# One step of delay for the turned and projected rows in a four-layer sparse graph-attention kernel

### What does this kernel compute?

```python
h = jnp.maximum(_layernorm(x, axis=-1), 0.0)
x = x + _L0_gnn_ref(h, adj, L0_gnn_W, L0_gnn_a)          # 4 heads, Wh = h @ W, elu at the end
h = jnp.maximum(_layernorm(x, axis=-1), 0.0)
x = x + _L1_gnn_ref(h, adj, L1_gnn_W, L1_gnn_a)          # 1 head, h @ W + att @ h
h = jnp.maximum(_layernorm(x, axis=-1), 0.0)
x = x + _L2_gnn_ref(adj, h, weights, biases, phis)       # 4 heads
h = jnp.maximum(_layernorm(x, axis=-1), 0.0)
x = x + _L3_gnn_ref(h, adj, Wq, bq, Wk, bk, Wv, bv)      # 4 heads, scores = q . k / 8
```

### What was edited?

ScalarE's copies of turned and of projected rows come one step later, and so does TensorE's projection: in step n, TensorE turns tile n and projects tile n-1; ScalarE copies the projected rows of tile n-2 and then the turned rows of tile n-1. In steps 30 and 31 the order is the old one; step 30 also makes up for the step in arrears. For tables 1 and 2 there are eight places of 272 numbers for rows to be stored instead of four of 768, and four semaphores for the stores instead of two. Table 3 keeps its four places.

```diff
@@ -26,6 +26,7 @@
 PAY = 2 * D + 8 + SLOTS
 FLOATS = 26000
 LEAD = 4
+ROW = D + 16
 SPARED = 3
 ROOM = 10
 
@@ -476,7 +477,7 @@
         self.logged, self.scaled, self.shifted = sem("logged"), sem("scaled"), sem("shifted")
         self.hidden, self.turned, self.hT_ok = sem("hidden"), sem("turned"), sem("hT")
         self.projected, self.q_proj, self.tabbed = sem("proj"), sem("q_proj"), sem("tabbed")
-        self.tab_out, self.hw_ok = many("tab_out", 2), sem("hw")
+        self.tab_out, self.hw_ok = many("tab_out", 4), sem("hw")
         self.gat, self.own_in = many("gat", 8), many("own", 4)
         self.scored, self.p_ok, self.normal, self.asked = sem("scored"), sem("p"), sem("normal"), sem("asked")
         self.weighed, self.shared, self.spared, self.agg = sem("weighed"), sem("shared"), sem("spared"), sem("agg")
@@ -565,7 +566,7 @@
         return table.rearrange("(t p) d -> p t d", p=P)[:, a:b + 1:b - a, :]
 
     def tab_sem(self, n):
-        return self.tab_out[n // 2 % 2]
+        return self.tab_out[n // 2 % 4]
 
     def units(self, l, n):
 
@@ -577,11 +578,18 @@
 
     def stored(self, l, n):
 
-        return 128 * (l - 1) + (16 if l < 3 else 32) * (n // 4 + 1)
+        return 64 * (l - 1) + (16 if l < 3 else 32) * (n // 8 + 1)
 
     def scores(self, L, n):
         k, H = KS[ORDER[n]] + 1, L.heads
         return [a[:, n % 2, 0:k * H].rearrange("p (k h) -> p k h", h=H) for a in (self.sc, self.pr)]
+
+    def made_row(self, l, n, count=1):
+
+        if l == 3:
+            return self.tb[:, n % 4:n % 4 + count, :]
+        slots = self.tb[:].rearrange("p s w -> p (s w)")[:, 0:8 * ROW].rearrange("p (s w) -> p s w", w=ROW)
+        return slots[:, n % 8:n % 8 + count, :]
 
     def project_bank(self, l, n):
         return (7, 5)[n % 2] if l == 3 else (7, 5, 4, 2)[n % 4]
@@ -674,8 +682,8 @@
 
     def sp_layer(self, e, L):
         if L.n:
-            for j in range(2):
-                e.wait_ge(self.tab_out[j], self.stored(L.n, 30))
+            for j in range(4):
+                e.wait_ge(self.tab_out[j], self.stored(L.n, 24 + 2 * j))
             self.sp_own(e, L, 0)
         if L.n == 0:
             self.sp_sorted(e)
@@ -865,9 +873,9 @@
         st = self.stat[:, 16 * (n % 2):16 * (n % 2) + 16]
         e.wait_ge(self.shifted, T * (l - 1) + n + 1)
         if l == 1:
-            if n >= 4:
-                e.wait_ge(self.tab_sem(n), self.stored(1, n - 4))
-            h = self.tb[:, n % 4, 0:D]
+            if n >= 8:
+                e.wait_ge(self.tab_sem(n), self.stored(1, n - 8))
+            h = self.made_row(1, n)[:, 0, 0:D]
         else:
             e.wait_ge(self.turned, self.units(l, n) - 1)
             h = self.hb[:, n % 2, :]
@@ -885,10 +893,15 @@
     def act_row(self, e, l, n):
 
         H = LAYERS[l].heads
-        tb, o, w = self.tb[:, n % 4, :], self.bank(self.project_bank(l, n)), D + 2 * H if l < 3 else 2 * D
+        tb, o, w = self.made_row(l, n)[:, 0, :], self.bank(self.project_bank(l, n)), D + 2 * H if l < 3 else 2 * D
         e.wait_ge(self.projected, T * l + n + 1)
-        if l > 1:
-            e.wait_ge(self.tab_sem(n), self.stored(l, n - 4) if n >= 4 else self.stored(l - 1, 28 + n))
+        if l == 2:
+            e.wait_ge(self.tab_sem(n), self.stored(2, n - 8) if n >= 8 else self.stored(1, 24 + n))
+        elif l == 3 and n >= 4:
+            e.wait_ge(self.tab_sem(n - 4), self.stored(3, n - 4))
+        elif l == 3 and n == 0:
+            for j in range(4):
+                e.wait_ge(self.tab_out[j], self.stored(2, 24 + 2 * j))
         if l == 1:
             e.activation(tb[:, D:D + 2], o[:, D:D + 2], ACT.Copy).then_inc(self.tabbed)
         elif l == 2:
@@ -899,10 +912,10 @@
             e.activation(tb[:, 0:2 * D], o, ACT.Copy).then_inc(self.tabbed)
         if n % 2:
             e.wait_ge(self.tabbed, T * l + n + 1)
-            e.dma_start(self.pair(self.tab_d[l][0:N, :], n - 1)[:, :, 0:w], self.tb[:, (n - 1) % 4:(n - 1) % 4 + 2, 0:w],
+            e.dma_start(self.pair(self.tab_d[l][0:N, :], n - 1)[:, :, 0:w], self.made_row(l, n - 1, 2)[:, :, 0:w],
                         allow_slow_non_contiguous=True).then_inc(self.tab_sem(n), 16)
             if l == 3:
-                e.dma_start(self.pair(self.q_d, n - 1), self.tb[:, (n - 1) % 4:(n - 1) % 4 + 2, 2 * D:3 * D],
+                e.dma_start(self.pair(self.q_d, n - 1), self.made_row(3, n - 1, 2)[:, :, 2 * D:3 * D],
                             allow_slow_non_contiguous=True).then_inc(self.tab_sem(n), 16)
 
     def act_exp(self, e, L, n):
@@ -968,9 +981,13 @@
                 self.act_below(e, n)
             self.act_scale(e, l, n)
             self.act_hidden(e, l, n)
-            if n:
+            if 1 < n < T - 1:
+                self.act_row(e, l, n - 2)
+            if 0 < n < T - 1:
+                self.act_turned(e, l, n - 1)
+            if n >= T - 2:
                 self.act_row(e, l, n - 1)
-            self.act_turned(e, l, n)
+                self.act_turned(e, l, n)
         if l < 4:
             self.act_row(e, l, T - 1)
 
@@ -1548,7 +1565,10 @@
         if L.n < 3:
             for n in range(T):
                 self.pe_hidden(e, L.n + 1, n)
-                self.pe_project(e, L.n + 1, n)
+                if 0 < n < T - 1:
+                    self.pe_project(e, L.n + 1, n - 1)
+                if n >= T - 2:
+                    self.pe_project(e, L.n + 1, n)
 
 
 def program(nc, x, adj, W0, a0, W1, a1, weights, biases, phis, Wq, bq, Wk, bk, Wv, bv, out):
```

More of the change, by code:

```diff
@@ L1504, in pe_hidden @@
         j = n % 2
-        h = self.tb[:, n % 4, 0:D] if l == 1 else self.hb[:, j, :]
+        h = self.made_row(1, n)[:, 0, 0:D] if l == 1 else self.hb[:, j, :]
         e.wait_ge(self.hidden, T * l + n + 1)
@@ L1607, in _ @@
                 with e.Else():
-                    for j in range(2):
-                        e.wait_ge(s.tab_out[j], s.stored(3, 30))
+                    for j in range(4):
+                        e.wait_ge(s.tab_out[j], s.stored(3, 24 + 2 * j))
                     e.nop().then_inc(halt)
```

### What did one profiled run look like?

The page is one execution under the profiler, slowest core; times in us unless marked ns, Lnnn a source line. Parts: engine busy times, 40 slices in busy tenths (PEclk is TensorE's granted clock), DMA queues, the critical chain, the costliest instruction groups (busy, mean ns, idle before and its releaser), DMA issues.

```text
span 1820.9 us, 11226 instructions
## 1 busy us (share of the span) xinstructions
PE 512.4 (28%) x2092; PEld 264.8 (15%) x2092; DVE 1486.3 (82%) x2358; ACT 526.8 (29%) x2035; POOL 1117.3 (61%) x1201
## 2 busy tenths in 40 slices
PE   4772102321122234313323365255553000000000
PEld 3551101110011112101111122122221000000000
DVE  2879937979999959768988598598884997999997
ACT  3330004422233313212222243133332543233332
POOL 1000167777777367777775477777772777577772
PEclk9675555555555555555555577666666555555555
DMA  9999768554444245454443365555554777577772
GB/s 348 389 393 387 222 234 197 134 119 133 130 130 130 63 141 143 135 122 133 134 129 104 96 171 163 130 156 154 155 147 143 242 224 232 173 233 215 235 232 68
DMA packets 169076, 328.53 MB, mean 180 GB/s; under 512 B 37790, under 2 KB 80807, under 8 KB 169000
## 3 DMA queue, kind: packets, MB, share of 16 engines
q0 software_dynamic: 65920, 197.88, 39.5%
q1 hardware_dynamic: 81320, 104.47, 17.1%
q10 hardware_dynamic: 21760, 25.40, 4.1%
HBM read 288.94 MB, written 38.72 MB: 180 GB/s over the span
## 4 chain that ended last, share of the span: by engine, by line
POOL 33%; DVE 33%; issue 25%; DMA 5%; ACT 2%; PE 2%; SPq 0%; ACTq 0%; POOLq 0%; DVEq 0%
POOL s_ring L754 31%; DVE s_y L1353 9%; DVE s_sc L1267 4%; DVE s_ring L1265 4%; DVE s_ring L1337 4%; DVE s_y L1365 3%; DMA s_ring<-s_tab,s_idx 3%; POOL s_pay L743 2%; DVE ps L1362 1%; DMA s_adj<-in_adj_dram 1%; PE ps L1498 1%; DVE s_stat L1018 1%; DVE s_xs L1389 1%; DVE s_xs L1384 1%; DVE s_xs L1382 1%
## 5 line engine op out<-in xcount | busy, mean ns | idle before, releaser
L754 POOL DMA_INDIRECT s_ring<-s_tab,s_idx x1104 | 1049.5, 951 | 444.4 <-issue 360.7
L1353 DVE TENSOR_REDUCE s_y<-s_ring 128x256 f32<-128x1792 f32 (+9 forms) x96 | 429.2, 4471 | 0.1
L1337 DVE TENSOR_TENSOR s_ring<-s_ring,ps 128x1792 f32<-128x1792 f32 (+9 forms) x96 | 260.2, 2711 | 1.3
L918 ACT ACTIVATE s_pr<-s_sc,s_least 128x9 f32<-128x9 f32 (+12 forms) x384 | 114.4, 301 | 341.1 <-DVE s_least L1271 171.2
L743 POOL DMA_INDIRECT s_pay<-s_pay_t,s_rank_i x32 | 31.5, 986 | 220.6 <-DVE s_rank_i L1128 211.2
L1509 PE MATMUL ps<-s_ident,s_hb 128*128 128x128 f32 x128 | 41.9, 428 | 382.6 <-ACT s_hb L874 360.5
L1537 PE MATMUL ps<-s_wx,s_hT 128*128 128x258 f32 (+1 forms) x256 | 134.8, 682 | 30.3 <-ACT s_hT L883 29.3
L1250 DVE SCALAR_TENSOR_TENSOR s_sc<-s_ring 128x28 f32<-128x28 f32 (+18 forms) x96 | 17.8, 186 | 146.2 <-DMA s_ring<-s_tab,s_idx 146.0
L856 ACT ACTIVATE s_stat<-s_stat 128x1 f32<-128x1 f32 x96 | 28.3, 294 | 373.6 <-DVE s_stat L1021 373.6
L1529 PE MATMUL ps<-s_wx,s_hT 128*128 128x512 f32 x128 | 109.8, 1008 | 32.8 <-ACT s_hT L883 32.2
L938 ACT ACTIVATE s_ring<-s_ring,s_pr 128x64 f32<-128x64 f32 x384 | 95.1, 334 | 77.1 <-DVE s_pr L1285 77.1
(11 more groups left out here) (173 smaller groups left out, 1167.5 us busy)
## 6 DMA issues: line engine op xcount, KB each, us to landing
s_adj<-in_adj_dram SPq DMA_DIRECT2D x32, 2048.0 KB, 19.7
s_ring<-s_tab,s_idx POOLq DMA_INDIRECT x1104, 3.0
s_tab<-s_tb ACTq DMA_DIRECT2D x16, 512.0 KB, 3.3
s_ring<-s_tab SPq DMA_DIRECT2D x16, 512.0 KB, 4.7
s_ring<-s_pay SPq DMA_DIRECT2D x16, 264.0 KB, 3.0
s_tab<-s_tb ACTq DMA_DIRECT2D x16, 264.0 KB, 2.4
s_ring<-s_tab SPq DMA_DIRECT2D x16, 264.0 KB, 3.0
s_tab<-s_pay_t ACTq DMA_DIRECT2D x16, 260.0 KB, 6.9
```

The source lines that it names most:

```text
L754: e.indirect_dma_start(g[:, k, 0:L.row], None, self.tab_d[L.n], bass.IndirectOffsetOnAxis(ap=self.idx[:, t, k:k + 1], axis=0)).then_inc(se ...
L918: m = e.activation(p[:, :, h], s[:, :, h], ACT.Exp, bias=self.least[:, j, h:h + 1], scale=-1.0, accum_out=self.total[:, j, h:h + 1])
L1337: e.tensor_tensor(g, g, wide(p, 3, L.hd), ALU.mult).then_inc(self.weighed)
L1353: e.tensor_reduce(y, g[:, :, 0:D].rearrange("p k d -> p d k"), AX, ALU.add).then_inc(self.agg)
```

### What were the times without the change?

| | |
|---|---|
| time, median of 3 runs | 1824.21 us (1822.74 to 1824.25) |
| the profiled execution's own time | 1822.66 us |
| its span | 1820.9 us |
| VectorE (DVE) busy | 1486.3 us, 82% |
| GpSimd (POOL) busy, of it the gathers of L754 | 1117.3 us, 61%; 1049.5 us |
| ScalarE (ACT) busy | 526.8 us, 29% |
| TensorE (PE) busy | 512.4 us, 28% |
| chain that ended last, by engine | POOL 33%, DVE 33%, issue 25%, DMA 5%, ACT 2%, PE 2% |
| ScalarE waiting for VectorE's statistics (L856) | 373.6 us in 96 waits |
| GpSimd waiting for the store of the queries, once, ahead of layer 3 | 30.4 us |

### What was expected?

The prediction took GpSimd's gathers and VectorE to bound the kernel inside the layers. To 1824.2 us it added 4.6 for table 3's end and took off 0.5 for a gain: about 1828.3 us, between 1824.0 and 1833.0.

### Faster or slower?

The edit hardly moved the run time (+0.33%).

The kernel after the change takes 1830.41 us (median of 10 runs, 1828.33 to 1833.99), the kernel before 1824.23 us on the same chip (10 runs, 1822.74 to 1827.1). The ratio is 1.0033, with a 95% interval of 1.0024 to 1.0043: 6 us slower. The profiled execution took 1827.33 us, with a span of 1825.6 us.

What follows compares the result with a forecast made beforehand.

Steps and rivals of the forecast that it cites:

- nothing would be won inside the layers: Inside the layers: TensorE waits taken from ScalarE are off the path, so the gain is 0 to 1 us.
- The gain of up to 1 us: Inside the layers: VectorE might get exponentials earlier, a gain of 0 to 1 us, with 0.5 in the sum.
- the ends of tables 1 and 2 would take the catch-up for nothing: Ends of tables 1 and 2: 7.5 us before the last statistics leave time for one more 2.1 us projection.
- the end of table 3 would not: End of table 3: catch-up in series makes the last copy, and all of layer 3, 4.6 us later.
- The projection of tile 30: End of table 3: runs after tile 30's turned copy, from 1383.5 to 1387.1 us.
- The projection of tile 29: End of table 3: starts at about 1374.6 us behind tile 28's copies and ends at 1381.0.
- the three outcomes: Whole kernel: faster by over 0.2%, chance 0.05; within 0.2%, 0.37; slower by over 0.2%, 0.58.
- The way to the other side: TensorE's higher clock some 3 us earlier in the catch-up, ScalarE's freed waits give 2 us in layers; about 1823 us.

Runs made afterwards that it cites:

- the four experiments: Kernel after, edited: table 3 in old order, 0.9998; old order throughout, 0.9994; late order in table 3 alone, 1.0033; catch-up in step 29, 1.0008 (ratios to kernel before).

### Why was the prediction right, and where it was too small?

**The cause.** The change costs 6 us (1830.41 against 1824.23 us, ratio 1.0033, interval 1.0024 to 1.0043) because the step in arrears is made up for in step 30 of table 3, the last but one. There ScalarE waits 5.76 us for the projection of tile 29 before it copies tile 30's turned rows, so that after the last tile's statistics two projections have still to run, one behind the other, before the store that the next layer's first gather waits for. From those statistics to that gather it took 12.2 us before and 18.8 us after. With table 3 alone back in the old order the kernel took 1822.53 us, against 1823.04 us for the kernel before on the same chip (ratio 0.9998); with the late order in table 3 alone it took 1828.64 us (1.0033); with the catch-up one step earlier, in step 29, 1824.33 us (1.0008).

**That nothing would be won inside the layers: right.** The prediction read that ScalarE mostly waits for VectorE, and that VectorE waited only 1.9 us for exponentials in two and a half layers. Between 1020 and 1370 us VectorE waited 1.3 us for them before and 1.3 us after. ScalarE's idle time ahead of its copies of turned rows fell from 33.0 to 26.0 us between 640 and 1385 us, and no time came of it. The gain of up to 1 us that the prediction allowed, with 0.5 us in its sum, was not seen: with the late order in tables 1 and 2 and the old one in table 3 the kernel took 1822.53 us, with the old order in all three 1822.64 us. These runs would not show half a microsecond, though.

**That the ends of tables 1 and 2 would take the catch-up for nothing: right.** The four matmuls of a projection took 2.1 us there, and the last statistics come late enough. The stretch to the next gather was 8.19 and 9.43 us before, 8.22 and 9.43 us after.

**That the end of table 3 would not: right in the mechanism, too small in the size.** The prediction laid the catch-up out in series and had the last copy of projected rows 4.6 us later; with 0.5 us off for a gain inside the layers it came to 1828.3 us, 4.1 us over the kernel before, where 6 us were measured. Three things make up the 2 us that were missing.

The first is inside the sum. The projection of tile 30 was put at 3.6 us, the duration at TensorE's higher clock, and took 5.07 us (1380.80 to 1385.87 us), since the clock was at the lower level again when it began, after 2.47 us in which TensorE waited for ScalarE. The projection of tile 29 was put at 6.4 us and took 5.60 us, 0.8 us less, since the higher clock came earlier in it. The two misses partly cancel, which is luck: counted from the last statistics, the last copy came 11.42 - 6.38 = 5.0 us later, 0.4 us more than the forecast.

The second is the 0.5 us of gain that were taken off and not seen.

The third, the 1 us that is left and the largest of the three, lies behind the last copy, where the prediction had no change at all. From there to the first gather it took 5.2 to 5.9 us in the three profiles with the old order in table 3, 6.03 us with the late order in table 3 alone and 7.34 us in the profile after. Two profiles do not tell a cost of the catch-up from scatter between executions, and the cause stays open.

The kernel before was also a fortunate base to count from: its last projection ran wholly at the higher clock and the stretch to its last copy was 6.38 us, against 7.54 and 7.89 us in two kernels with the same order in table 3. Against the mean of these three the last copy comes 4.2 us later, not 5.0.

**The range** of 1824.0 to 1833.0 us held the result, and the likeliest of the three outcomes, slower by over 0.2%, came. The way to the other side that the prediction named happened only in its first half: the higher clock came some microseconds earlier, which gave the 0.8 us of tile 29's projection, but it was gone when tile 30's began. ScalarE's freed waits gave nothing back that shows.

### What carries over to other kernels?

A software pipeline that is made one step deeper has to pay that step back at its end, and where the next phase waits for the last result, the end is on the path even if no step inside is. Ask what the consumer's engine queue holds behind the wait: ScalarE could not take the next tile's turned rows past its wait for the old tile's projection. If the step has to be made up for, do it a step earlier than the last but one, where another engine still has work of its own to hide it; here that brought the loss from 0.33% down to 0.08%. And before an engine is relieved of waits, look at what it waits for instead: ScalarE waits for VectorE's scores and statistics in every step, 373.6 us in 96 waits for the statistics alone, so that a shorter wait for TensorE was only moved.

### What did the runs show of the hardware?

TensorE's clock was back at its lower level at the end of a pause of 2.5 us. Stretches of the kernel after (from:to, length, busy time of PE, PEld, DVE, ACT and POOL, then the granted clock as a share of full speed, DMA share, GB/s; a clock between 0.50 and 1.00 is the mean of a stretch that holds both levels):

```profile
1372.00:1376.00 4.00, 3.66 (x6) 1.18 (x5) 3.97 (x2) 0.69 (x2) 0.00 (x0) 0.50 0.00 0
1376.00:1378.40 2.40, 2.33 (x7) 0.87 (x6) 2.37 (x2) 0.00 (x0) 0.00 (x0) 0.79 0.00 0
1378.40:1380.80 2.40, 0.00 (x0) 0.00 (x0) 1.11 (x4) 1.31 (x4) 0.00 (x0) 0.92 0.23 87
1380.80:1383.00 2.20, 2.20 (x3) 1.16 (x4) 0.00 (x0) 1.23 (x4) 0.00 (x0) 0.50 0.77 266
1383.00:1385.00 2.00, 2.00 (x5) 0.54 (x5) 0.00 (x0) 0.00 (x0) 0.00 (x0) 0.79 0.00 0
1385.00:1389.00 4.00, 3.05 (x11) 1.20 (x9) 0.00 (x0) 1.15 (x3) 0.00 (x0) 1.00 0.00 0
```

TensorE works at 0.50, which is 1.2 GHz, and gets the full 2.4 GHz towards the end of tile 29's projection. It keeps it through most of the pause, in which it does nothing (1.00 from 1378.40 to 1380.20 us), and stands at 0.50 from 1380.50 us on, just before tile 30's four matmuls begin; they took 3.48 us, against 1.99 us for tile 31's at 1.00. With the late order in table 3 alone the same pause of 2.47 us was followed by four matmuls of 3.54 us, and with the catch-up a step earlier a pause of 2.10 us by four of 3.51 us. In the kernel before, the same time held only a pause of 0.82 us:

```profile
1380.00:1382.00 2.00, 1.98 (x5) 1.09 (x5) 1.19 (x4) 0.68 (x3) 0.00 (x0) 0.63 0.00 0
1382.00:1384.00 2.00, 0.61 (x3) 0.38 (x4) 0.00 (x0) 1.74 (x5) 0.00 (x0) 1.00 0.01 4
1384.00:1388.00 4.00, 3.40 (x10) 1.36 (x10) 0.00 (x0) 0.48 (x2) 0.00 (x0) 1.00 0.02 4
```

There the clock rose at the end of tile 30's projection and stayed at 1.00 through tile 31's. But a short pause is no warrant for that. In the kernel with the eight places and the old order in all three tables, the same place held a pause of 0.88 us:

```profile
1379.20:1380.10 0.90, 0.02 (x2) 0.00 (x1) 0.00 (x0) 0.85 (x3) 0.00 (x0) 1.00 0.03 9
1380.10:1381.10 1.00, 0.44 (x2) 0.20 (x2) 0.00 (x0) 0.98 (x3) 0.00 (x0) 1.00 0.00 0
1381.10:1382.10 1.00, 0.97 (x2) 0.49 (x3) 0.00 (x0) 0.00 (x0) 0.00 (x0) 0.94 0.00 0
1382.10:1384.00 1.90, 1.90 (x3) 0.34 (x1) 0.00 (x0) 0.00 (x0) 0.00 (x0) 0.50 0.04 9
```

The clock is still full through the pause, the transposes and the start of the last tile's projection, and falls while its four matmuls run; they took 2.97 us. In the kernel with table 3 alone put back to the old order it was at 1.00 through a pause of 1.68 us, fell during the transposes behind it (0.61 from 1382.10 to 1383.10 us), and the four matmuls took 3.24 us. So these three kernels do the same work at this place and differ in when the clock fell, and from the last statistics to the last copy they took 6.38, 7.89 and 7.54 us. What sets the moment is not shown here. The Trainium skill says of this clock, in "TensorE: Matmul & The Clock Gate", Part 1, that the default state is the throttled one, that activity releases it, and that the moment differs from run to run. The rows above agree with 0.50 and 1.00 as the two levels, and with a moment that differs between executions.

The last store of the queries, 256 KB, was less even than its size suggests. From its issue to the first gather that waits for it, it took 1393.37 - 1388.81 = 4.6 us in the kernel before and 1398.22 - 1392.18 = 6.0 us in the kernel after, and 3.9, 3.9, 4.7 and 4.5 us in the four experiments, in their order. No run here shows why, and 6.0 us was seen once.
